# LSTM into GRU, one core: tanh(c) read from PSUM, the cell and reset-gate work of a step in another order, first loads in another order

### What is the reference?

```python
def lstm_step(carry, xw_t):                 # xw_t = x_t @ Wx + b
    prev_h, prev_c = carry
    a = xw_t + prev_h @ Wh                  # i, f, o, g of 128 columns each
    next_c = sigmoid(f) * prev_c + sigmoid(i) * tanh(g)
    next_h = sigmoid(o) * tanh(next_c)

def gru_step(h, xs):                        # x is now x + lstm(x)
    z = sigmoid(xzt + h @ U_z + vz)         # vz, vr, vh = cond @ C_* + b_*
    r = sigmoid(xrt + h @ U_r + vr)
    hh = tanh(xht + r * h @ U + vh)
    h = (1.0 - z) * h + z * hh

x = x + lstm(x, cond)
x = x + gru(cond, x)
```

### What does the change do?

For steps t >= 2 the c that `th` reads is written to 32 unused columns of the LSTM bank in PSUM, and the c that the next step multiplies is made a second time, in SBUF, behind `H`. ScalarE takes `th` ahead of `tz`, VectorE makes `H` ahead of `An`, and TensorE's `An` matmuls move from the end of a slot into the next slot, behind the LSTM's. Besides, the first loads are issued in another order and by another queue (Wx second, `cond` behind `b`, x1 behind the C weights), x0 is transposed and copied before `cond`, and the late copies of x and their transposes move by a slot.

```diff
+        def c_in_psum(t):
+            return t >= 2
+
+        def c_for_th(t):
+            if c_in_psum(t):
+                return lstm_ps[t // TG % 2][:, TG * L:TG * L + N]
+            return gates[:, (t + 1) % 2, L:L + N]
...
-                     2 * TG: (4, as_groups(X2_ODD[:, 1:2, :])[:, 0], xT_groups[:, 1]),
-                     2 * TG + 1: (4, as_groups(X2_ODD[:, 2:4, :]), xT_groups[:, 2:4])}
+                     2 * TG + 1: (4, as_groups(X2_ODD[:, 1:2, :])[:, 0], xT_groups[:, 1]),
+                     2 * TG + 2: (4, as_groups(X2_ODD[:, 2:4, :]), xT_groups[:, 2:4])}
...
             sp.dma_start(x0_rows[:, :], x_groups[0]).then_inc(x0_in, 16)
+            sp.dma_start(Wx_sb[:, :], Wx).then_inc(wx_in, 16)
             sp.dma_start(Wh_sb[:, :], Wh).then_inc(wh_in, 16)
-            sp.dma_start(x1_rows[:, :], x_groups[1]).then_inc(x1_in, 16)
             for j, w in enumerate((C_r, C_z, C)):
                 sp.dma_start(gC[:, j, :], w).then_inc(gc_in, 16)
+            sp.dma_start(x1_rows[:, :], x_groups[1]).then_inc(x1_in, 16)
...
-            act.dma_start(cond_rows[:, :], cond).then_inc(cond_in, 16)
             act.dma_start(b_cols[:, :], b.rearrange("(g d) -> d g", g=NG),
                           allow_slow_non_contiguous=True).then_inc(b_in, 16)
-            act.dma_start(Wx_sb[:, :], Wx).then_inc(wx_in, 16)
+            act.dma_start(cond_rows[:, :], cond).then_inc(cond_in, 16)
...
+                if t < T:
+                    act.wait_ge(c_ready, t + 2)
+                    nc.scalar.activation(th[:, t % 2, :], c_for_th(t), ACT.Tanh,
+                                         scale=0.5).then_inc(th_ready, 1)
                 if g >= 1:
                     act.wait_ge(z_pre, g + 1)
                     nc.scalar.activation(tz[:, g % 2, :], z_cols(g), ACT.Tanh, scale=0.25).then_inc(z_ready, 1)
                 if t < T:
-                    act.wait_ge(c_ready, t + 2)
-                    nc.scalar.activation(th[:, t % 2, :], gates[:, (t + 1) % 2, L:L + N], ACT.Tanh,
-                                         scale=0.5).then_inc(th_ready, 1)
...
                     dve.wait_ge(gates_ready, t + 1)
+                    if t >= 3:
+                        dve.wait_ge(c_kept, t - 2)
                     stt(vu[:, b_, :], gates[:, b_, 0:2 * N], 1.0, gates[:, b_, 2 * N:4 * N],
                         ALU.add, ALU.mult).then_inc(vu_ready, 1)
                     dve.wait_ge(vu_ready, t + 1)
-                    stt(gates[:, 1 - b_, L:L + N], vu[:, b_, N:2 * N], 0.5, vu[:, b_, 0:N],
+                    stt(c_for_th(t), vu[:, b_, N:2 * N], 0.5, vu[:, b_, 0:N],
                         ALU.mult, ALU.add).then_inc(c_ready, 1)
...
-                if g >= 1:
-                    dve.wait_ge(z_ready, g + 1)
-                    stt(An[:, gb_, :], tz[:, gb_, :], -1.0, g_cols(g - 1), ALU.add, ALU.mult).then_inc(an_ready, 1)
                 if t < T:
                     dve.wait_ge(th_ready, t + 1)
                     stt(H[:, hc:hc + N], gate_o[:, b_, :], 1.0, th[:, b_, :],
                         ALU.add, ALU.mult).then_inc(h_ready, 1)
+                    if c_in_psum(t) and t < T - 1:
+                        stt(gates[:, 1 - b_, L:L + N], vu[:, b_, N:2 * N], 0.5, vu[:, b_, 0:N],
+                            ALU.mult, ALU.add).then_inc(c_kept, 1)
+                if g >= 1:
+                    dve.wait_ge(z_ready, g + 1)
+                    stt(An[:, gb_, :], tz[:, gb_, :], -1.0, g_cols(g - 1), ALU.add, ALU.mult).then_inc(an_ready, 1)
...
                 if g >= 0:
                     if g == 0:
                         pe.wait_ge(gw_in, 48)
-                    pe.wait_ge(x1_ready, g + 1)
                     if g % 2 == 0:
                         pe.wait_ge(r_seeded, g // 2 + 1)
+                    if g >= 2:
+                        pe.wait_ge(an_ready, g)
+                        mm(r_cols(g), gU_r_neg[:, :], An[:, (g - 1) % 2, :])
+                    pe.wait_ge(x1_ready, g + 1)
                     gru_x(g, 0)
...
                     mm(hh_cols(g), gU_half[:, :], RH[:, g % 2, :]).then_inc(hh_pre, 1)
-                if 1 <= g < T - 1:
-                    pe.wait_ge(an_ready, g + 1)
-                    mm(r_cols(g + 1), gU_r_neg[:, :], An[:, g % 2, :])
```

More of the change, by code:

```diff
@@ L148, in lstm_then_gru_residual @@
         c_ready = sem("c_ready")
+        c_kept = sem("c_kept")
         h_ready = sem("h_ready")
@@ L314, in seed_r @@
                                ).then_inc(r_seeded, 1)
+            act.wait_ge(xT_ready, 1)
+            nc.scalar.mul(X2[:, 0:P], x0T_ps[:, 0:P], 2.0).then_inc(x2_ready, 1)
+            nc.scalar.mul(X4[:, :], x0T_ps[:, 0:P], 4.0).then_inc(x4_ready, 1)
             act.wait_ge(condT_ps_ready, 1)
@@ L320, in _ @@
             nc.scalar.copy(condT[:, :], cond_ps[:, 0:N]).then_inc(condT_ready, 1)
-            act.wait_ge(xT_ready, 1)
-            nc.scalar.mul(X2[:, 0:P], x0T_ps[:, 0:P], 2.0).then_inc(x2_ready, 1)
-            nc.scalar.mul(X4[:, :], x0T_ps[:, 0:P], 4.0).then_inc(x4_ready, 1)
             def slot(t):
@@ L544, in fill @@
                 for _ in range(n):
-                    mm(lstm_ps[min(t + 1, T - 1) // TG % 2][:, :], busy[:, :].to_broadcast([P, P]),
+                    mm(lstm_ps[0][:, :], busy[:, :].to_broadcast([P, P]),
                        busy[:, :].to_broadcast([P, BANK]))
@@ L558, in _ @@
             keep_busy(r_ps[1], 2)
-            pe.wait_ge(cond_in, 16)
-            pe.wait_ge(ident_ready, 1)
-            mm_first(cond_ps[:, 0:N], cond_rows[:, :], ident[0:N, 0:N]).then_inc(condT_ps_ready, 1)
             keep_busy(r_ps[1], 1)
             pe.wait_ge(x0_in, 16)
+            pe.wait_ge(ident_ready, 1)
             mm_first(x0T_ps[:, 0:P], x0_rows[:, :], ident[:, :]).then_inc(xT_ready, 1)
-            keep_busy(r_ps[1], 2).then_inc(opened, 1)
+            keep_busy(r_ps[1], 1)
+            pe.wait_ge(cond_in, 16)
+            mm_first(cond_ps[:, 0:N], cond_rows[:, :], ident[0:N, 0:N]).then_inc(condT_ps_ready, 1)
+            keep_busy(r_ps[1], 1).then_inc(opened, 1)
             pe.wait_ge(first_seeded, NG + 1)
@@ L669, in slot @@
                     pe.wait_ge(x2_late, 2)
-                    x_transpose(1, (0, 1, 2, 3)).then_inc(xT_ready, 1)
+                    x_transpose(1, (0, 1))
+                if t == 2 * TG + 1:
+                    x_transpose(1, (2, 3)).then_inc(xT_ready, 1)
                 if 1 <= k < Q - 1:
```

### Where does the old version spend its time?

How to read it: one execution, slowest core, us unless ns; L and a number is a source line. 1 busy time by engine, 2 the same in 40 slices (tenths; PEclk the granted TensorE clock), 3 DMA queues, 4 the chain that set the end, 5 groups by cost and what they waited for, 6 DMA issues and landing times.

```text
span 73.8 us, 4031 instructions
## 1 busy us (share of the span) xinstructions
PE 65.5 (89%) x1662; PEld 56.8 (77%) x1662; DVE 44.1 (60%) x251; ACT 44.1 (60%) x245; POOL 13.1 (18%) x46
## 2 busy tenths in 40 slices
PE   5985897999999799999999999999999999779720
PEld 2335797988998799999999999889988998777310
DVE  1053657667776786676677667666766676666410
ACT  0750765687758775787578757875787575754300
POOL 4859110111111111111111111111111111111000
PEclk9999999999999999999999999999999999999995
DMA  0397720000000000001001100100010001000001
GB/s 5 71 328 205 264 107 0 0 9 4 13 0 0 9 0 9 0 0 44 0 0 44 36 9 0 42 11 0 9 34 11 0 0 35 9 0 9 19 16 36
DMA packets 3626, 2.56 MB, mean 35 GB/s; under 512 B 873, under 2 KB 3209, under 8 KB 3609
## 3 DMA queue, kind: packets, MB, share of 16 engines
q1 hardware_dynamic: 2760, 1.97, 8.8%
q10 hardware_dynamic: 720, 0.28, 1.4%
q0 software_dynamic: 128, 0.07, 0.3%
HBM read 1.79 MB, written 0.52 MB: 31 GB/s over the span
## 4 chain that ended last, share of the span: by engine, by line
PE 79%; DMA 6%; ACT 4%; issue 3%; DVE 2%; ACTq 1%
PE hz_ps L500 26%; PE lstm_ps L500 24%; PE r_ps L500 16%; PE o_ps L500 7%; DMA Wx_sb<-in_L_cond_Wx_dram 6%; ACT tz L351 3%; PE y_ps L500 2%; PE y_ps L515 2%; PE y_ps L507 1%; ACTq L289 1%; ACTq L288 1%; DVE y_rows L489 0%; ACT gates L330 0%; ACT th L355 0%; DVE vu L394 0%
## 5 line engine op out<-in xcount | busy, mean ns | idle before, releaser
L280 POOL TENSOR_TENSOR X<-X,H 128x32 f32<-128x32 f32 x32 | 8.1, 254 | 52.2 <-DVE H L394 52.2
L500 PE MATMUL hz_ps<-X,gW 128*64 128x32 f32 x256 | 13.0, 223 | 0.0
L500 PE MATMUL lstm_ps<-H,Wh_sb 128*64 128x32 f32 x248 | 12.6, 223 | 0.2 <-DVE H L394 0.2
L372 ACT ACTIVATE hh<-hz_ps 128x32 f32<-128x32 f32 x32 | 6.3, 197 | 10.7 <-PE hz_ps L500 10.7
L500 PEld LDWEIGHTS hz_ps<-RH,gU_half 128*64 128x64 f32 x124 | 7.0, 135 | 7.2 <-DVE RH L394 4.8
L394 DVE SCALAR_TENSOR_TENSOR Pz<-tz,hh 128x32 f32<-128x32 f32 x32 | 6.1, 192 | 10.7 <-ACT hh L372 10.6
L500 PE MATMUL hz_ps<-RH,gU_half 128*64 128x32 f32 x124 | 9.6, 226 | 2.6 <-ACT tz L351 1.5
L330 ACT ACTIVATE gates<-lstm_ps 128x96 f32<-128x96 f32 x32 | 8.0, 250 | 5.0 <-PE lstm_ps L500 4.8
L500 PEld LDWEIGHTS hz_ps<-X,gW 128*64 128x64 f32 x256 | 10.3, 138 | 0.0
L500 PEld LDWEIGHTS lstm_ps<-H,Wh_sb 128*64 128x64 f32 x248 | 9.8, 136 | 0.5 <-issue 0.5
L394 DVE SCALAR_TENSOR_TENSOR vu<-gates 128x64 f32<-128x64 f32 x32 | 7.2, 225 | 4.4 <-ACT gates L330 1.4
(11 more groups left out here) (89 smaller groups left out, 136.2 us busy)
## 6 DMA issues: line engine op xcount, KB each, us to landing
x_rows<-in_x_dram SPq DMA_DIRECT2D x1, 512.0 KB, 3.6
out_dram<-y_rows SPq DMA_DIRECT2D x8, 64.0 KB
Wh_sb<-in_L_cond_Wh_dram SPq DMA_DIRECT2D x1, 256.0 KB, 4.0
Wx_sb<-in_L_cond_Wx_dram ACTq DMA_DIRECT2D x1, 256.0 KB, 4.6
x_rows<-in_x_dram SPq DMA_DIRECT2D x2, 64.0 KB
gC<-in_L_cond_C_r_dram SPq DMA_DIRECT2D x1, 64.0 KB, 3.3
gC<-in_L_cond_C_z_dram SPq DMA_DIRECT2D x1, 64.0 KB, 3.1
gC<-in_L_cond_C_dram SPq DMA_DIRECT2D x1, 64.0 KB, 4.0
```

The costliest lines, as they stand in the source:

```text
L280: nc.gpsimd.tensor_tensor(X1[:, c:c + N], X2[:, g * N:(g + 1) * N], H[:, hc:hc + N], ALU.add).then_inc(x1_ready, 1)
L372: nc.scalar.activation(hh[:, g % 2, :], hh_cols(g), ACT.Tanh, scale=0.5).then_inc(hh_ready, 1)
L500: last = nc.tensor.matmul(out_[c:c + STRIP], lhsT[:, c:c + STRIP], rhs, start=False, stop=False, skip_group_check=True)
```

### What were the times without the change?

| what | value |
|---|---|
| time, median of 3 runs | 75.92 us (75.83 to 75.94) |
| the profiled execution's own time | 75.68 us |
| its span in the trace | 73.8 us |
| TensorE busy, matmul / weight load | 65.5 us (89%) / 56.8 us (77%) |
| VectorE / ScalarE / GpSimd busy | 44.1 (60%) / 44.1 (60%) / 13.1 us (18%) |
| ScalarE `hh` waits for TensorE | 10.7 us in 31 waits |
| ScalarE `tz` waits for TensorE | 4.7 us in 31 waits |
| TensorE `lstm_ps` waits for the load of Wx | 1.0 us, once |

### What did the forecast say?

Two loops of about 1.88 us, one through c, th, H and one through tz, hh, were taken to set the step. 75.92 + 1.9 (seeds) - 0.5 (start) = 77.3 us, range 74.8 to 78.3.

### Faster or slower?

Change in run time: +2.5%.

The changed kernel takes 77.88 us (77.51 to 78.75, four runs) against 75.88 us: 1.0248 times as long, 95% interval 1.0211 to 1.0285. The profiled execution took 77.89 us with a span of 75.8 us, 2.0 us more than before.

The account below looks back on a forecast made before the run.

Parts of the forecast that it names:

- tz would move from 0.69 to about 0.85 us behind the gates and hh from 1.37 to about 1.53: Mid-kernel steps: with th first on ScalarE, tz starts about 0.85 us and hh about 1.53 us after the gates.
- The cost lies in the order on ScalarE, and taking An's matmuls out of the gap ahead of the recurrent matmuls is a gain: Mid-kernel steps: ScalarE's th-before-tz order is the cost seen; An's matmuls leave the gap before the recurrent ones; no separate size.
- The seeds then lengthen 14 steps by 0.07 and six by 0.15 us, 1.9 us in sum: ScalarE's bias seeds between hh and next gates: gates at 1.95 us with pairs, about 2.03 with bank seeds; 1.9 us lost.
- Steps without seeds stay near 1.88: Mid-kernel steps without bias seeds: hh still waits for tz, ahead of the recurrent matmuls, so they stay near 1.88 us.
- The new order of the first loads wins 0.5 us: Kernel start: Wx issued before Wh and no longer behind two loads; 0.5 us won, as Wh lands just behind.
- Little comes from the place of c: Mid-kernel steps: c in PSUM instead of SBUF for th was expected to bring little by itself; no size given.
- If the shorter path of c, th and H sets the step, it takes 1.84 us: Strongest opposing case: seeds find room, steps take some 1.84 us, about 74.1 us with the start; faster overall 0.27.

### Why was the prediction right, and where its steps missed?

The main cause of the slowdown: in each step the tanh of z (tz) starts some 0.17 us later behind the gates tanh, so the tanh of the GRU candidate (hh) is late by as much, and the bias seeds, which ScalarE makes between hh and the next gates tanh, no longer fit into the step. In the profiles steps 3 to 30 lost 2.7 us, 2.5 of them in the steps in which seeds are made; an earlier start gave 0.7 back. Two parts of the change each hold tz back: ScalarE takes th, the tanh of the cell, ahead of it, and TensorE runs An's matmuls (a part of the sum for r) ahead of the matmuls of G that tz needs. With tz ahead of th again the kernel took 77.72 us, with An's matmuls left out 77.92 us, against 77.88 us for the change; with both of these it took 75.70 us, and steps 3 to 30 summed to 52.87 us against 52.85 before the change.

Two things bound this. An's matmuls were left out, not put back into their old place, and the second c and the new place of H on VectorE were not undone one by one: the sums show only that all these cost nothing on balance once tz is early.

Point by point:

- *tz would move from 0.69 to about 0.85 us behind the gates and hh from 1.37 to about 1.53.* Right: 0.87 and 1.55 in nearly every step.
- *The cost lies in the order on ScalarE, and taking An's matmuls out of the gap ahead of the recurrent matmuls is a gain.* This step failed. The matmuls were moved, not removed, and stand now ahead of G's matmuls. With tz ahead of th again, tz still waited for those and came at 0.82 us, against 0.72 with An's matmuls left out as well, and the step grew through th and H instead, to about 1.97 us. In the old gap there was nothing to gain: in steps without seeds the next gates tanh came 0.64 us behind the end of H in the kernel before, and also with tz first and An's matmuls moved or left out. So the forecast of a slower kernel rested on one of two causes; the other alone, An's matmuls with tz first, gave 77.72 us.
- *The seeds then lengthen 14 steps by 0.07 and six by 0.15 us, 1.9 us in sum.* The mechanism was right, the size too small. Steps with a pair grew by 0.11 (1.878 to 1.988) and those with a bank seed by 0.16 (1.915 to 2.077), together 2.5 us. From hh to the gates the pair takes 0.42 to 0.43 and the bank seed 0.51 us, as forecast. So most pair steps missed by 0.03 us, 0.02 of it hh's later place; a few steps were longer still, as VectorE's copy of the output rows delayed vu by 0.05 us in three steps with a bank seed and VectorE's RH came late in two with a pair. With the seeds moved into the next slot and all else as changed, the time was 76.77 us, with hh just as late. That is half of the 2.1 us expected from it: VectorE's copy of the output rows then delayed vu by 0.14 us in six steps, and the first gates tanh came 0.3 us later in that profile.
- *Steps without seeds stay near 1.88.* They took 1.909 against 1.884, 0.2 us in eight steps. H is ready 0.04 us earlier, 1.20 us behind the gates instead of 1.24, but the next gates tanh comes 0.70 us behind it instead of 0.64: the candidate's matmuls, which start behind tz at 1.21, stand ahead of the recurrent ones on TensorE.
- *The new order of the first loads wins 0.5 us.* In the profiled execution the first gates tanh came 0.67 us earlier, 6.77 for 7.44. Alone, on the kernel before, the new start won 0.37 us (75.55 against 75.92). Over the seven profiles of kernels with this start that first tanh came anywhere from 6.47 to 7.37 us, and the ten runs with the start alone spread from 74.81 to 75.73 us. The term has the right sign; the spread is larger than the term.
- *Little comes from the place of c.* Mis-sized: with c for th back in SBUF the kernel took 78.73 us, 0.85 us more. Ahead of tz, th took 197 ns from PSUM and 231 ns from SBUF (behind tz, 192 and 222), and tz follows th by 0.09 us instead of 0.13. In a step whose loop runs through th and then tz, that later start of tz counts: hh came at 1.58 instead of 1.55, and steps without seeds took 1.931 instead of 1.909 us. Writing c to PSUM took VectorE 200 ns instead of 192. The Trainium skill, page "VectorE: DVE Perf Modes", section "The TRN2 errata — SBUF-src ops pay a fixed extra latency per instruction", has ScalarE pay a smaller fixed cost for a PSUM source than for an SBUF source, 172 against 224 cycles at 1.2 GHz; the 43 ns worked out from that are an estimate, the traces show the same sign and 30 to 34 ns. The Trainium skill, page "ScalarE: Activation LUTs", section "What ACT_TABLE_LOAD costs", says that back-to-back ACTIVATEs overlap by about 93 ns; here tz starts 0.09 us behind a th of 0.20, an overlap of 0.11.
- *If the shorter path of c, th and H sets the step, it takes 1.84 us.* The length was right, but nearly no step comes down to it. With An's matmuls left out and tz first, the steps without seeds took 1.871 us on average, as th then stands behind tz at 0.80 us or later. Four steps of that profile in which tz let th start at 0.77 took 1.83 to 1.84 us. In the changed kernel th does start at 0.78, but the candidate's matmuls hold the recurrent ones back.

The total, forecast at 77.3 us, came out at 77.88 us: the loss in the steps was 2.7 us instead of 1.9, and the start gave 0.7 us instead of 0.5 in the profiled execution.

### What carries over to other kernels?

When two recurrences share in-order engines, write down each closed loop with the work that stands between its links, and add up the loops again after each reordering: putting one loop's operation first puts it into the other loop. Count the work that used the slack, here the seeds between hh and the gates, because a result that comes later by less than its own slack can still push that work onto the path. An operation moved to another gap of the same engine is not removed; look at which loop closes in the new gap, and take away both suspects together before calling either innocent.

### What was not expected of the hardware?

The start differs between profiles of one instruction order. The changed kernel and the kernel with only tz put first again have the same loads and the same matmuls up to the first gates tanh, which came at 6.77 and 6.47 us. The kernel with only the start changed has this order of loads and first matmuls too. Here are the filler matmuls (which keep TensorE busy) and the matmuls behind them that transpose x0, in the timeline of the changed kernel and then of the kernel with only the start changed (start us, us, engine, line, operation, count).

```profile
3.04 1.15 PE L524 MATMUL r_ps<-busy 128*64 128x512 bf16 x6
4.15 0.44 PE L524 MATMUL r_ps<-ident,x_rows 128*64 128x128 f32 x4
```

```profile
3.04 1.49 PE L507 MATMUL r_ps<-busy 128*64 128x512 bf16 x6
4.44 0.69 PE L507 MATMUL r_ps<-ident,x_rows 128*64 128x128 f32 x4
```

The same six fillers took 1.15 and 1.49 us, the four matmuls of the transpose 0.44 and 0.69, with a granted TensorE clock of 1.00 shown for both. In the second profile this work, and no load, stood on the chain of waits until 6.4 us, so the earlier Wx could win no more than the 0.16 us seen there. What makes these matmuls faster or slower in a given execution was not settled.
